# Reordering a software-pipelined attention loop: second projection one step later in another PSUM bank, two small DMA transfers ahead of a large one, statistics behind two reductions

### What does this kernel compute?

```python
h = _layernorm(x) * (1 + ca) + sa
q, k, v = split(h @ Wq.T + bq), split(h @ Wk.T + bk), split(h @ Wv.T + bv)
q, k = apply_rope(q), apply_rope(k)          # x * cos + rot(x) * sin
att = softmax(where(tril, q @ k.T / sqrt(8), -inf))
x = x + ga * ((att @ v) @ Wo.T + bo)
h = _layernorm(x) * (1 + cb) + sb
# router, top 2 of 8 experts, each expert takes its 768 best tokens: gelu(h w1 + b1) w2 + b2
x = x + gb * _layernorm(moe(h)) * ln_g + ln_b   # gb multiplies the normalised sum
```

### Which lines change?

Seven edits of order. The second projection moves from step 3 to step 4 and is written to the values' bank instead of the work bank; the rotary multiplication behind it moves from VectorE's step 4 to 5. On SyncE's queue `den_spread` and the first `max_out` go ahead of `swap_halves`. On ScalarE `part1` and `part2`, on GpSimd `rope_sum`, `rest1` and `part3`, each move one step later. The statistics of the residual (`stats`, over the sum that `residual` leaves in X) move from ahead of the two maxima of step 15 to behind them. No operation is added or taken away.

```diff
-PROJ_STEPS = (2, 3)
-ROPE_STEPS = (3, 4)
+PROJ_STEPS = (2, 4)
+ROPE_STEPS = (3, 5)
...
                 den_in(i, 1 - par)
+                den_spread(i)
+                max_out(i, 1)
                 if a:
                     swap_halves(i + 2)
-                den_spread(i)
-                max_out(i, 1)
                 max_rows(i, par, 1)
...
-                        project(i + 2, par, PROJ_STEPS.index(t))
+                        project(i + 2, par, PROJ_STEPS.index(t), PROJ_STEPS.index(t))
...
-                    if a and t in (6, 7):
-                        part1(i + 2, t - 6)
-                    if a and t in (8, 9):
-                        part2(i + 2, t - 8)
+                    if a and t in (7, 8):
+                        part1(i + 2, t - 7)
+                    if a and t in (9, 10):
+                        part2(i + 2, t - 9)
...
-                    if a and t in (5, 6):
-                        rope_sum(i + 2, t - 5)
-                    if a and t in (9, 10):
-                        part3(i + 2, t - 9)
+                    if a and t in (6, 7):
+                        rope_sum(i + 2, t - 6)
+                    if a and t in (10, 11):
+                        part3(i + 2, t - 10)
...
-                    if a and t in (7, 8):
-                        rest1(i + 2, t - 7)
+                    if a and t in (8, 9):
+                        rest1(i + 2, t - 8)
...
-                        rope_part(i + 2, ROPE_STEPS.index(t))
+                        rope_part(i + 2, ROPE_STEPS.index(t), ROPE_STEPS.index(t))
...
                     if t == 15:
                         residual(i)
-                        dve.wait_ge(s["x2_sb"], i + 2)
-                        stats(i, i, "statO", bstO, mvO)
                     ring(i, t, m)
+                dve.wait_ge(s["x2_sb"], i + 2)
+                stats(i, i, "statO", bstO, mvO)
```

### What did one profiled run look like?

The page is one execution under the profiler, slowest core; times in us unless marked ns, Lnnn a source line. Parts: engine busy times, 40 slices in busy tenths (PEclk is TensorE's granted clock), DMA queues, the critical chain, the costliest instruction groups (busy, mean ns, idle before and its releaser), DMA issues.

```text
span 657.5 us, 11205 instructions
## 1 busy us (share of the span) xinstructions
PE 434.9 (66%) x3881; PEld 238.0 (36%) x3881; DVE 422.3 (64%) x1004; ACT 277.3 (42%) x365; POOL 355.3 (54%) x502
## 2 busy tenths in 40 slices
PE   4726988888787878887788773310148999996000
PEld 2313343433433434334343222110114776785000
DVE  4839777778776696687855812767786555212187
ACT  5410666667566666577644651010003223422032
POOL 6260196565954766558625954100037777777344
PEclk9855799999889997999978787655557999999555
DMA  8644334565345453544342062310002234221544
GB/s 229 189 96 98 71 83 98 120 143 104 76 94 111 109 116 77 125 105 114 102 115 63 25 187 50 125 8 0 0 18 51 83 83 116 84 83 53 153 127 128
DMA packets 71831, 62.65 MB, mean 95 GB/s; under 512 B 14744, under 2 KB 63128, under 8 KB 71776
## 3 DMA queue, kind: packets, MB, share of 16 engines
q1 hardware_dynamic: 67808, 54.01, 33.7%
q0 software_dynamic: 3072, 6.49, 3.6%
q10 hardware_dynamic: 896, 1.44, 0.9%
HBM read 32.19 MB, written 26.06 MB: 89 GB/s over the span
## 4 chain that ended last, share of the span: by engine, by line
PE 30%; DVE 28%; issue 11%; DMA 10%; POOL 9%; SPq 6%; ACT 4%; DVEq 0%; POOLq 0%; ACTq 0%
DVE nmx L1300 10%; PE S L629 6%; PE S L812 3%; PE S L639 3%; PE S L803 3%; PE S L585 3%; POOL acc_scr L1185 3%; DVE rope L1504 3%; DVE rope L1260 2%; PE S L558 2%; DMA turned<-rope 2%; SPq L319 2%; PE S L541 2%; ACT xn L834 2%; PE S L783 1%
## 5 line engine op out<-in xcount | busy, mean ns | idle before, releaser
L1300 DVE TENSOR_REDUCE nmx<-S 128x2 f32<-128x768 f32 (+3 forms) x176 | 190.0, 1117 | 39.3 <-PE S L565 38.6
L876 ACT ACTIVATE PT<-S 128x1024 f32<-128x1024 f32 x160 | 159.1, 1021 | 86.1 <-PE S L585 85.8
L1076 POOL TENSOR_SCALAR_AFFINE_SELECT PT<-PT 128x256 f32<-128x256 f32 x256 | 103.0, 435 | 95.8 <-ACT PT L876 95.6
L558 PE MATMUL S<-Kt,Qt 48*128 48x128 bf16 (+3 forms) x512 | 72.0, 334 | 44.9 <-DVE nmx L1300 43.1
L1175 POOL DMA_INDIRECT ACC<-h_scr,Qt x48 | 50.7, 1057 | 77.9 <-issue 76.3
L629 PE MATMUL S<-PT,V 128*32 128x512 f32 (+3 forms) x1056 | 89.2, 458 | 3.6 <-POOL PT L1076 2.5
L585 PE MATMUL S<-Qt,Kt 50*128 50x384 bf16 (+3 forms) x512 | 64.8, 319 | 14.4 <-DVE nmx L1300 8.1
L1185 POOL DMA_INDIRECT acc_scr<-PT,Qt x48 | 49.0, 1021 | 14.6 <-issue 13.7
L1006 ACT ACTIVATE PT<-S,Qt 128x768 f32<-128x768 f32 x32 | 28.8, 900 | 65.4 <-PE S L803 65.4
L565 PE MATMUL S<-masks 64*128 64x128 bf16 (+2 forms) x704 | 56.3, 241 | 0.0
L558 PEld LDWEIGHTS S<-Kt,Qt 48*128 48x128 bf16 x512 | 22.1, 101 | 90.0 <-DVE nmx L1300 65.5
(11 more groups left out here) (188 smaller groups left out, 658.6 us busy)
## 6 DMA issues: line engine op xcount, KB each, us to landing
qk_scr<-parts SPq DMA_DIRECT2D x31, 192.0 KB, 2.8
Qt<-qk_scr SPq DMA_DIRECT2D x30, 192.0 KB, 4.1
Kt<-qk_scr SPq DMA_DIRECT2D x30, 192.0 KB, 4.8
acc_scr<-zero SPq DMA_DIRECT2D x8, 512.0 KB, 5.4
V<-in_w SPq DMA_DIRECT2D x16, 256.0 KB
qk_scr<-parts SPq DMA_DIRECT2D x30, 128.0 KB, 2.8
turned<-rope SPq DMA_DIRECT2D x28, 128.0 KB, 2.7
h_scr<-h SPq DMA_DIRECT2D x9, 256.0 KB, 2.5
```

The source lines that it names most:

```text
L558: pe.matmul(bank[:, e * w:e * w + w], Qt[rows, par, j, P * qt:P * qt + P], Kt[rows, par, j, 0:w], start=(e == 0), stop=False, skip_group_c ...
L876: act.activation(o, banks, ACT.Exp, scale=SCALE).then_inc(s["score_free"], 1)
L1076: pool.affine_select(out=blocks, in_=blocks, compare_op=ALU.is_ge, fill=0.0, base=0, pattern=[[0, 2], [1, P]], channel_multiplier=-1).then ...
L1300: dve.tensor_reduce(o, S[:, 2 * slot:2 * slot + 2, 0:heads * w].rearrange("p h (e n) -> p h e n", e=heads), axis=AX_X, op=ALU.max, negate= ...
```

### How fast was the old version?

| | |
|---|---|
| median of 3 runs | 652.79 us (649.98 to 661.65) |
| profiled execution | 659.26 us, span 657.5 us |
| busy: PE, DVE, ACT, POOL | 434.9, 422.3, 277.3, 355.3 us |
| stretch 200 to 250 us, inside the loop: PE, DVE, ACT, POOL | 41.19, 38.49, 33.13, 28.51 us of 50 |
| mean granted clock of TensorE | 0.825 of full speed |

### What was expected?

VectorE was taken to limit each body's first half, TensorE the second. Denominators 2.0 us plus statistics 0.5, less about 1.5 for the later swap, gave 1.0 us per body; six bodies give 6 of 653: 647 us, range 637 to 656.

### Faster or slower?

New time over old: 1.0398, so slower.

The changed kernel took 677.70 us (median of 4 runs, 674.75 to 679.18). Some executions of a kernel fall into a slower state, so the ratios in this document compare the other, fast runs alone, while the medians are those of all runs. The ratio to the kernel before is 1.0398, with a 95% interval of 1.0325 to 1.0472: slower, where 647 us was forecast. The profiled execution spans 676.7 us instead of 657.5. The same instructions run on every engine (11205 in both), and their busy times are nearly the same (PE 440.5 us, DVE 421.5, ACT 278.3, POOL 357.0), so most of what grew is waiting.

What follows compares the result with a forecast made beforehand.

Steps and rivals of the forecast that it cites:

- The denominators would come in time, worth 2.0 us in each body: Between a body's halves: denominators sent ahead of the swap arrive in time for the inversion, ending VectorE's 2.04 us wait.
- The swap would start near 2 us later, and about 1.5 us of that be lost: SyncE's queue: swap starts near 247.4 instead of 245.2, behind a denominator transfer awaiting its write; costs about 1.5 us per body.
- a gain of 1.0: Net per body: 2.0 us from denominators and 0.5 from statistics, less about 1.5 lost on the later swap.
- The 3.75 us: Swap of the rotary halves: its landing takes 3.75 us after the last issue and stays unchanged.
- 2.62 us of issues: Swap of the rotary halves: issuing its transfers takes 2.62 us and stays unchanged.
- The strongest way to the other side: Each body: swap ends 2 us later, exponentials held 1 us longer, about 659 us; chance of slower 0.07.
- GpSimd's remainder behind two more masks: GpSimd's part of the slower case: after ScalarE, its remainder behind two more masks helps hold exponentials 1 us longer per body.
- The moved statistics could give at most 0.56 us in each body: VectorE before the first rotary product: it idled 0.56 us there, the most the move can give; 0.5 was counted.

### Why was the prediction wrong?

**The main cause.** The change makes the rotary sum and the split behind it late, by its later steps and by the hold of the swap together (the swap now stands behind a transfer that waits for a write to land). GpSimd works in the order of its program, and there the normalisation of the attention output stood behind the last part of the split. So the lateness reached TensorE's output projection, and through it the residual that begins the next body: TensorE's wait for the normalisation rose from 1.1 to 9.8 us in six bodies. With the normalisation moved ahead of that part, and the rest of the change left in, that wait fell to 2.0 us and the kernel took 659.3 us instead of 677.7, 1.0075 of the time before instead of 1.040.

Not all of this is the loss made good. The same move in the kernel before gave a ratio of 0.990 (0.975 to 1.005), and in the profiled runs it gained 4 to 6 us in the sixth body after the first residual, which the change had not slowed. In the five bodies ahead of that one (bodies 1 to 5), which took 209.8 us before and 225.5 with the change, the move brought back 10.6 of the 15.7 us. With the swap put back at its old place in the queue and nothing else undone, 10.8 of the 15.7 us came back there, and the kernel took 669.7 us. Either cure removes about two thirds of the loss in these bodies, which fits one chain of which the hold and the place of the normalisation are two links.

The Trainium skill says of the queues of ScalarE, VectorE and GpSimd, in "PSUM — Partial Sum Buffer", section "Engine vs sequencer instructions", that they are strict first-in-first-out. The traces agree: with the two pieces exchanged in the program, the normalisation started 33.4 us after the residual instead of 35.6.

**The denominators would come in time, worth 2.0 us in each body.** This step failed, and it carried the forecast of a gain. The transfer that reads the denominators back was taken as held by the swap alone. It must also wait for the landing of its own write. By the landings in the trace of before, the write was in place 17.2 to 18.1 us after the residual in bodies 1 to 5, and the read went out behind the swap at 17.9 to 18.9; in the body that the prediction read, it went out at 18.1, right behind the landing. In the changed kernel the write landed at 18.4 to 18.6 us, 4.06 us from the start of its second issue in one of these bodies, and the read went out ahead of the swap at 18.5 to 18.6. So it gained no place; VectorE's wait fell from 13.0 to 10.0 us over six bodies, 0.5 us in each. Nor was the wait worth its length: with the two transfers put ahead of the swap and nothing else changed, the read went out at 17.0 to 17.6 us and VectorE's wait fell to 2.4 us, but the kernel took 673.1 us, ratio 1.030. For a transfer that GpSimd issues, the Trainium skill, in "DMA: Bandwidth & Descriptors", section "Anatomy of one DMA — SWDGE (gpsimd) path", states a fixed cost of about 2.0 us, mostly the receipt of the write. No run here times that path by itself; the write here is issued by SyncE.

**The swap would start near 2 us later, and about 1.5 us of that be lost.** The mechanism was right, the size was not. The swap started 19.4 to 20.8 us after the residual in bodies 1 to 5 instead of 15.2 to 16.1, so some 4 us later, and these five bodies grew by 3.1 us each, where a gain of 1.0 was forecast. A wait for the landing of the denominators' write and nothing else, put ahead of the swap in the kernel before, cost 2.2% (672.2 us, ratio 1.0216), although the swap then started only 1.7 to 2.7 us after the rotary product. The 3.75 us that the prediction read for the swap's landing count from the start of its last issue, so they overlap the 2.62 us of issues by 0.6; both terms were left as they were, and the sum did not change by it.

**The strongest way to the other side** was named: the swap ends late, and ScalarE and "GpSimd's remainder behind two more masks" hold the exponentials, for 659 us. It had the right engines, and with the queue's order changed alone its path is the one that the trace shows: TensorE waited 21.6 us for late exponentials, where the kernel before had 3.6. For the whole change it missed the piece that mattered most. The prediction followed the late sum to the exponentials and put at nothing what else GpSimd does behind the split, the normalisation.

**The moved statistics could give at most 0.56 us in each body.** They gave no time: moved alone, they took the kernel to 665.8 us, ratio 1.018 (1.007 to 1.030). With this edit alone the first rotary product did come earlier in three of five bodies, 9.8 us after the residual against 10.3 in most bodies before, and at 11.0 to 11.1 in the other two; in the changed kernel it came at 11.1 in four of five. Where the statistics are moved, the denominators' write landed 18.0 to 19.3 us after the residual, in the kernel before at 17.2 to 18.1. Why this edit costs was not found.

**What stays open.** The three parts alone cost 3.0% (queue's order), 1.9% (steps) and 1.8% (statistics), and together 4.0%. In the kernel before with only the queue's order changed the cost came by another way, through ScalarE: it stood ahead of the first splitting step, and TensorE waited up to 4.8 us for the exponential behind it. With only a wait for the write put ahead of the swap, TensorE shows no wait for the normalisation at all, and 16.8 of the 19.0 us that the five bodies lost are busy time for the same matmuls, at a granted clock of 0.87 instead of 0.95. In the changed kernel 5.2 of the 15.7 us are of that kind, at 0.92, and 10.5 are idle time of TensorE. What lowered the clock in each kernel was not separated, and each of these splits rests on one profiled run.

### What carries over to other kernels?

Before moving a transfer up a queue, find out what it waits for itself: a read that must wait for the landing of a write gained 1.2 us at most here by going ahead of other work, and held all that then stood behind it. When a step of a pipeline is made later, list on each in-order engine everything that follows it in the program up to the end of the iteration, and look for the one piece that begins the next iteration; put that piece first.

### What did the runs show of the hardware?

A pause of TensorE was followed by the lower clock level. The changed kernel in stretches of 3 us (stretch; length, then busy time of PE, PEld, DVE, ACT and POOL with instructions; granted clock, DMA share, GB/s):

```profile
173.10:176.10 3.00, 2.62 (x44) 1.14 (x36) 0.97 (x3) 1.40 (x2) 0.00 (x0) 1.00 0.08 20
176.10:179.10 3.00, 0.42 (x6) 0.21 (x6) 2.74 (x3) 0.00 (x0) 0.00 (x0) 1.00 0.76 177
179.10:182.10 3.00, 2.53 (x10) 1.91 (x10) 0.00 (x0) 1.54 (x2) 2.85 (x4) 0.50 0.20 66
182.10:185.10 3.00, 3.00 (x28) 2.02 (x28) 2.50 (x4) 1.65 (x2) 3.00 (x8) 0.50 0.14 33
185.10:188.10 3.00, 3.00 (x22) 1.95 (x26) 2.39 (x5) 1.80 (x3) 3.00 (x4) 0.50 0.02 5
188.10:191.10 3.00, 3.00 (x40) 1.16 (x36) 1.90 (x2) 2.02 (x3) 2.06 (x5) 0.79 0.51 115
```

After a stretch in which it was busy for 0.42 us of 3.00, TensorE ran for 9 us at a granted clock of 0.50, the level of 1.2 GHz, though it was busy nearly all the time. By an estimate from these rows, 9 us at half the clock lose 4.5 us of work, more than the 2.6 us of the pause. From the first residual to the seventh TensorE was busy 208.9 us before the change, at a mean granted clock of 0.93, and for the same instructions 213.7 us at 0.91 in the changed kernel and 222.3 us at 0.87 with only the swap held.
